# Attention weights: one square over two tiles, the remainders and multiply-adds side by side, another split of halvings and roundings

### Which function is being tuned?

```python
attn, a_scale = fq_act(einsum('bhnd,bhmd->bhnm', q, k) * attn_scale)   # 8-bit levels
x_int = attn / a_scale; x_int = x_int - x_int.max(axis=-1, keepdims=True)
# _int_exp
x_int = maximum(x_int, n * x0_int)
qf = floor(x_int / x0_int)                       # "halvings"
r = x_int - x0_int * qf                          # "remainder"
exp_int = floor((r * (r + b_int) + c_int) * 2.0 ** (n - qf))   # square and power
ratio = exp_int.sum(-1) / exp_int                # logarithm and exponential here
rounds = round_ln(round(ratio)); attn = where(rounds >= 16, 0, 2.0 ** (-rounds))
out = einsum('bhnm,bhmd->bhnd', attn, v)
```

### What was edited?

`rem` becomes one PSUM tensor for both tiles, and ScalarE squares both tiles in one instruction, one step later than before. TensorE's order in a step becomes product with V, both scores, both remainders. The levels come one step later, GpSimd computes the halvings of both tiles in one instruction and VectorE computes none. VectorE rounds 12 of 16 tiles instead of 10: all odd tiles (in the step after that of their scores) and tiles 2, 6, 10 and 14; ScalarE rounds tiles 0, 4, 8 and 12. VectorE's multiply-adds of the two tiles stand next to each other at the end of its step, behind the rounding.

```diff
-            rem = [ps6(f"rem{k}", [P, N]) for k in range(2)]
+            rem = ps6("rem", [P, 2, N])
...
-            LVL, HLV, POW, REM, EXP_, LOG, RATIO, BITS, TRN, WGT, SUM, COPY = 1, 1, 1, 2, 2, 3, 3, 4, 4, 5, 6, 7
-            ON_VECTOR = sorted([2 * n + 1 for n in range(GRP)] + [4, 12])
+            RND, LVL, HLV, POW, REM, EXP_, LOG, BITS, TRN, WGT, SUM, COPY = 1, 2, 2, 2, 2, 3, 4, 5, 5, 6, 7, 8
+            ON_VECTOR = sorted([2 * n + 1 for n in range(GRP)] + [2, 6, 10, 14])
...
                     def halving(i, n):
                         m = (n - HLV) % 2
                         g.wait_ge(s_lev, pair(i, n, HLV) + 1)
-                        wait_from(g, s_rm, tile(i, n, HLV, 0) - 3)
+                        wait_from(g, s_rm, tile(i, n, HLV, 0) - 2)
                         g.sem_inc(s_seen, 1)
-                        g.tensor_scalar(halv[m][:, 0, :], lev[m][:, 0, :], s(MINV), s(MOFF), ALU.mult, ALU.add
-                                        ).then_inc(s_hp, 1)
+                        g.tensor_scalar(halv[m][:, :, :], lev[m][:, :, :], s(MINV), s(MOFF), ALU.mult, ALU.add
+                                        ).then_inc(s_hv, 1)
...
 # tensor engine, order of a step
-                        if on(REM):
-                            remainder(i, n, 0)
-                        if on(0):
-                            scores(i, n, 0)
-                        if on(REM):
-                            remainder(i, n, 1)
                         if on(SUM):
                             weighted(i, n)
                         if on(0):
+                            scores(i, n, 0)
                             scores(i, n, 1)
+                        if on(REM):
+                            remainder(i, n, 0)
+                            remainder(i, n, 1)
...
 # scalar engine
-                    def square(i, n, t):
-                        act.wait_ge(s_rm, tile(i, n, REM, t) + 1)
-                        act.activation(rem[t][:, :], rem[t][:, :], ACT.Square, scale=-1.0, bias=s(SQB)).then_inc(s_sq, 1)
+                    def square(i, n):
+                        act.wait_ge(s_rm, tile(i, n, EXP_, 1) + 1)
+                        act.activation(rem[:, :, :], rem[:, :, :], ACT.Square, scale=-1.0, bias=s(SQB)).then_inc(s_sq, 1)
...
-                        if on(REM):
-                            square(i, n, 0)
+                        if on(EXP_):
+                            square(i, n)
+                        if on(LOG):
+                            log(0)
                         if on(0) and 2 * n not in ON_VECTOR:
                             rounded(i, n, 0)
-                        if on(REM):
-                            square(i, n, 1)
                         if on(LOG):
-                            log(0)
                             log(1)
...
 # vector engine, after the levels (reciprocal moved up, halving dropped)
+                        if on(LOG):
+                            m = (n - LOG) % 2
+                            v.wait_ge(s_e, tile(i, n, LOG, 1) + 1)
+                            v.reciprocal(esum[m][:, 1, :], esum[m][:, 0, :]).then_inc(s_is, 1)
+                        if on(RND):
+                            rounded(i, n, RND, 1)
                         if on(BITS):
...
                         if on(WGT):
...
+                        if on(0) and 2 * n in ON_VECTOR:
+                            rounded(i, n, 0, 0)
+                        if on(EXP_):
+                            exponent(i, n, 0)
+                            exponent(i, n, 1)
```

More of the change, by code:

```diff
@@ L855, in tower_kernel @@
             s_lev = sem6("s2_levels")
-            s_hp = sem6("s2_halvings_by_gpsimd")
             s_hv = sem6("s2_halvings")
@@ L947, in put_v, with power @@
                                     v_scr[ds(bh, 1), :, :].rearrange("a p x -> p (a x)")).then_inc(s_vl[u], 16)
-                    def power(i, n, t, on):
+                    def power(i, n, t):
                         m = (n - POW) % 2
-                        g.wait_ge(s_hp, pair(i, n, HLV) + 1)
                         g.wait_ge(s_hv, pair(i, n, POW) + 1)
-                        if t and on(0):
-                            wait_rounded(g, i, n, 0, 1)
                         wait_from(g, s_e, tile(i, n, POW, t) - 3)
@@ L973, in step @@
                             halving(i, n)
-                            power(i, n, 0, on)
-                            power(i, n, 1, on)
+                            power(i, n, 0)
+                            power(i, n, 1)
                         if n == 1 and not first:
@@ L1002, in _ @@
                         step(ITER - 1, n, lambda lag: True, False, True)
-                    step(ITER, 0, lambda lag: lag > 0, True, True)
+                    for n in range(POW):
+                        step(ITER, n, lambda lag, n=n: n < lag, True, True)
                 @block.tensor
@@ L1008, in remainder @@
                         m = (n - REM) % GRP
[L1009 to L1012, removed]
+                        pe.wait_ge(s_hv, pair(i, n, REM) + 1)
                         wait_from(pe, s_e, tile(i, n, REM, t) - 1)
@@ L1016, in remainder @@
                             cs = slice(c * 512, (c + 1) * 512)
-                            pe.matmul(rem[t][:, cs], ident16[:, :], lev[m % 2][:, t, cs], start=True, stop=False)
-                            ins = pe.matmul(rem[t][:, cs], mident[:, :], halv[m % 2][:, t, cs], start=False, stop=True)
+                            pe.matmul(rem[:, t, cs], ident16[:, :], lev[m % 2][:, t, cs], start=True, stop=False)
+                            ins = pe.matmul(rem[:, t, cs], mident[:, :], halv[m % 2][:, t, cs], start=False, stop=True)
                         ins.then_inc(s_rm, 1)
@@ L1063, in _ @@
                 def _(act):
-                    def square(i, n, t):
-                        act.wait_ge(s_rm, tile(i, n, REM, t) + 1)
-                        act.activation(rem[t][:, :], rem[t][:, :], ACT.Square, scale=-1.0, bias=s(SQB)).then_inc(s_sq, 1)
+                    def square(i, n):
+                        act.wait_ge(s_rm, tile(i, n, EXP_, 1) + 1)
+                        act.activation(rem[:, :, :], rem[:, :, :], ACT.Square, scale=-1.0, bias=s(SQB)).then_inc(s_sq, 1)
                     def rounded(i, n, t):
                         u, q = divmod(2 * n + t, TPB)
-                        if q < 3:
-                            act.wait_ge(s_nb, i * 2 + u + 1)
+                        act.wait_ge(s_nb, i * 2 + u + 1)
                         act.wait_ge(s_sc, tile(i, n, 0, t) + 1)
@@ L1084, in log, with rounded @@
                             act.activation(ex[m][:, t, :], ex[m][:, t, :], ACT.Ln, scale=esum[m][:, 1, t:t + 1]).then_inc(s_ln, 1)
-                        if on(REM):
-                            square(i, n, 0)
+                        if on(EXP_):
+                            square(i, n)
+                        if on(LOG):
+                            log(0)
                         if on(0) and 2 * n not in ON_VECTOR:
                             rounded(i, n, 0)
-                        if on(REM):
-                            square(i, n, 1)
                         if on(LOG):
-                            log(0)
                             log(1)
                             act.wait_ge(s_ln, tile(i, n, LOG, 1) + 1)
-                            wait_from(act, s_rmu, pair(i, n, RATIO) - 1)
+                            wait_from(act, s_rmu, pair(i, n, LOG) - 1)
                             act.activation(rat[m][:, :, :], ex[m][:, :, :], ACT.Exp, scale=-1.0).then_inc(s_r, 1)
                     act.preload_act_table_set("natural_log_exp_and_others")
-                    pipelined(step, act, RATIO)
+                    pipelined(step, act, LOG)
                 @block.vector
                 def _(v):
[L1104 to L1111, removed]
+                    def rounded(i, n, lag, t):
+                        k = (n - lag) % GRP
+                        u, q = divmod(2 * k + t, TPB)
+                        v.wait_ge(s_nb, head(i, n, lag) + 1)
+                        v.wait_ge(s_sc, tile(i, n, lag, t) + 1)
+                        wait_from(v, s_lev, pair(i, n, lag) - 1)
+                        v.tensor_scalar(a16[k % 2][:, t, :], scp[:, :], s(C_ATT), nbst[u][:, q:q + 1],
                                         ALU.mult, ALU.add).then_inc(s_ad, 1)
@@ L1115, in exponent @@
                         m = (n - EXP_) % 2
-                        v.wait_ge(s_sq, tile(i, n, EXP_, t) + 1)
+                        if t == 0:
+                            v.wait_ge(s_sq, pair(i, n, EXP_) + 1)
+                            wait_from(v, s_r, pair(i, n, EXP_) - 1)
                         v.wait_ge(s_p, tile(i, n, EXP_, t) + 1)
-                        if t == 0:
-                            wait_from(v, s_r, pair(i, n, EXP_) - 1)
-                        v.scalar_tensor_tensor(out=ex[m][:, t, :], in0=rem[t][:, :], scalar=s(KAPPA),
```

(1 more changed line is left out.)

### What did one profiled run look like?

How to read it: one execution, slowest core, us unless ns; L and a number is a source line. 1 busy time by engine, 2 the same in 40 slices (tenths; PEclk the granted TensorE clock), 3 DMA queues, 4 the chain that set the end, 5 groups by cost and what they waited for, 6 DMA issues and landing times. The chain is left out here.

```text
span 5167.0 us, 76662 instructions
## 1 busy us (share of the span) xinstructions
PE 4170.7 (81%) x17358; PEld 1615.7 (31%) x17359; DVE 4323.4 (84%) x8540; ACT 3419.9 (66%) x3515; POOL 2031.3 (39%) x2005
## 2 busy tenths in 40 slices
PE   3376787788778888888888888888888626999999
PEld 1122111111112222222222222222222225776678
DVE  6852999999989999999999999999999885435555
ACT  2155444444479999999999999999999832111111
POOL 5000222222245555555555555555555330620045
PEclk9975555555555555555555555555555555999999
DMA  3012000000023333333333333333333315212233
GB/s 57 6 26 49 7 7 7 7 7 7 6 49 81 80 77 81 80 77 81 80 78 80 80 79 79 80 79 78 80 81 77 77 34 160 90 60 77 77 101 97
DMA packets 914558, 324.99 MB, mean 63 GB/s; under 512 B 829109, under 2 KB 900959, under 8 KB 914207
## 3 DMA queue, kind: packets, MB, share of 16 engines
q1 hardware_dynamic: 893000, 283.40, 23.1%
q0 software_dynamic: 21504, 40.93, 3.0%
HBM read 61.52 MB, written 61.36 MB: 24 GB/s over the span
## 5 line engine op out<-in xcount | busy, mean ns | idle before, releaser
L1031 PE MATMUL scp<-st 16*128 16x512 f16 x1536 | 790.2, 615 | 301.9 <-ACT a L1075 168.1
L959 POOL TENSOR_SCALAR pw<-halv 128x1024 int16<-128x1024 f16 x768 | 804.1, 1047 | 537.4 <-DVE halv L1146 326.7
L1121 DVE SCALAR_TENSOR_TENSOR ex<-rem,sc,pw 128x1024 f32<-128x1024 f32 x768 | 978.6, 1274 | 42.5 <-ACT rem L1066 38.6
L1017 PE MATMUL rem<-lev,ident 128*128 128x512 f16 x1536 | 951.3, 619 | 54.8 <-POOL halv L968 31.2
L1018 PE MATMUL rem<-halv,mident 128*128 128x512 f16 x1536 | 973.2, 634 | 0.0
L1084 ACT ACTIVATE ex<-ex,esum 128x1024 f32<-128x1024 f32 x768 | 837.9, 1144 | 0.0
L1066 ACT ACTIVATE rem<-rem,sc 128x1024 f32<-128x1024 f32 x768 | 820.0, 1077 | 20.4 <-PE rem L1018 13.3
L1097 ACT ACTIVATE rat<-ex 128x2048 uint16<-128x2048 f32 x384 | 733.8, 1911 | 19.5
L713 ACT ACTIVATE dab<-sdf 128x1024 f32<-128x1024 f32 x384 | 393.5, 1025 | 510.9 <-PE sdf L691 510.9
L968 POOL TENSOR_SCALAR halv<-lev,sc 128x1024 f16<-128x1024 f16 x384 | 459.1, 1195 | 678.6 <-PE rem L1018 446.7
L1111 DVE TENSOR_SCALAR a<-scp,sc,nbst 128x1024 int16<-128x1024 f32 x480 | 640.9, 1335 | 97.4 <-PE scp L1031 95.9
(11 more groups left out here) (277 smaller groups left out, 5554.8 us busy)
## 6 DMA issues: line engine op xcount, KB each, us to landing
xs_scr<-zero SPq DMA_DIRECT2D x17, 768.0 KB, 6.7
xr<-xs_scr SPq DMA_DIRECT2D x136, 96.0 KB, 1.9
ys_scr<-yo SPq DMA_DIRECT2D x136, 96.0 KB, 1.6
qk_scr<-qk SPq DMA_DIRECT2D x128, 48.0 KB, 1.7
st<-qk_scr SPq DMA_DIRECT2D x96, 64.0 KB, 2.0
st<-qk_scr POOLq DMA_DIRECT2D x96, 64.0 KB, 2.6
trb<-rmu SPq DMA_TRANSPOSE x384, 3.7
x_scr<-xT SPq DMA_DIRECT2D x16, 384.0 KB, 3.5
```

Source lines behind the costliest of these rows:

```text
L959: g.tensor_scalar(pw2[m][:, t, :], halv[m][:, t, :], -128.0, 128.0 * (127 + 1024), ALU.mult, ALU.add).then_inc(s_p, 1)
L1017: pe.matmul(rem[t][:, cs], ident16[:, :], lev[m % 2][:, t, cs], start=True, stop=False)
L1031: ins = pe.matmul(scp[:, c * 512:(c + 1) * 512], stage[u][:, 0, q * P:(q + 1) * P], stage[u][:, 1, c * 512:(c + 1) * 512], start=True, sto ...
L1121: v.scalar_tensor_tensor(out=ex[m][:, t, :], in0=rem[t][:, :], scalar=s(KAPPA), in1=pw2[m][:, t, :].bitcast(BF16), op0=ALU.add, op1=ALU.mu ...
```

### What were the times without the change?

| what | value |
|---|---|
| time, median of 3 runs | 5168.87 us (5167.13 to 5169.77) |
| profiled execution, its own time / span | 5168.69 us / 5167.0 us |
| busy over the span: PE, DVE, ACT, POOL | 4170.7, 4323.4, 3419.9, 2031.3 us |
| stretch 1500 to 3500 us: PE, DVE, ACT, POOL busy | 1758.55, 1908.49, 1979.49, 1090.25 us of 2000 |
| granted TensorE clock in that stretch | 0.50 |
| pairs in that stretch (count of `rmu` instructions) | 290 |
| `rat` exponential over both tiles (128x2048), mean | 1911 ns |

### Did it help?

Run time went up by 8.9%.

The changed kernel takes 5628.84 us (median of 4 runs, 5627.83 to 5629.23) against 5168.0 us before (median of 4 runs): ratio 1.0891, 95% interval 1.0872 to 1.091, so 461 us slower.

The account below looks back on a forecast made before the run. A serial loop through TensorE bounds: 7.6 and 8.65 us alternate, 8.1 us a pair, 1.2 more than before; times 384 pairs +460 us, so 5630 us, range 5480 to 5730.

Parts of the forecast that it names:

- The loop: Changed stage, serial through TensorE: 7.6 us where VectorE rounds tile 0, 8.65 where ScalarE does, alternating to 8.1 a pair.
- The wide square: ScalarE: one square of both tiles, estimated at 1.85 us, replaces two of 1.08 us.
- product with V held TensorE: TensorE, in the serial loop: the product with V needs about 0.45 us before the next can start.
- the faster clock: TensorE was taken to run at half clock; a rise was named only as a way to a faster kernel.
- By busy time alone a pair would need about 6.5 us: Changed stage: ScalarE and VectorE both lose work, so their busy time would allow about 6.5 us, from 6.90.
- the prediction's own terms: ScalarE: square 1.85 for two of 1.08, 0.30 us rounding off; VectorE: 0.58 us halving off, 0.33 rounding added.
- strongest rival: Changed stage: overlapped TensorE waits or a risen clock leave ScalarE and VectorE bounding, 6.5 to 6.6 us; about 5050 us; faster 0.07.
- GpSimd's wide halving ends well before its remainder and costs nothing: GpSimd: the halving of both tiles takes about 2.2 us, ready before the remainder needs it, adding no time.

### Why the time came out as predicted, and which steps of the reasoning did not hold

**Main cause.** The kernel became 461 us slower because its attention-weight stage went from 6.90 to 8.10 us a pair over 384 pairs. Two limits hold it there at once. One is a serial loop through TensorE: the remainders of both tiles, the product with V and the first scores, a rounding of these scores out of the one score buffer (by ScalarE only behind its square and first logarithm), the second scores, and the next remainders. It takes 8.00 us a pair when nothing else limits (measured with GpSimd's arithmetic left out: 5590.57 us). The other is VectorE, whose bits (`rmu`) and mask (`trb`) instructions are stretched from 0.74 and 0.67 to 1.58 and 1.52 us by GpSimd's instructions beside them, so that its own order needs 8.06 us a pair (measured with the remainders cut to one matmul: 5609.94 us, VectorE busy for 2000 of 2000 us). With both taken away the kernel takes 5085.18 us; with only one of them taken away it stays within 39 us of the changed kernel's 5628.84.

**The loop: right in its links, with small errors in its size.** The prediction said that TensorE would stand idle for a rounding between the scores of tile 0 and of tile 1, and that the next remainders could only follow: 7.6 us where VectorE rounds tile 0, 8.65 us where ScalarE does, mean 8.1. With GpSimd's arithmetic left out, the loops whose matmuls all ran at 1.2 GHz took 7.69 and 8.75 us on average, mean 8.22. The wide square took 1.94 us instead of the estimated 1.85, and the product with V held TensorE for 0.55 us instead of 0.45 (2517.59 to 2518.14 us in the changed kernel). The other way, some of the remainders and scores ran at the faster clock, which the sum had at half throughout; over all loops of the stretch the means are 7.40 and 8.60 us, together 8.00. Letting ScalarE round tiles 2, 6, 10 and 14 too made the kernel slower by 160 us, to 5788.81 us and 8.51 us a pair, though it took work off the busiest engine; busy time alone does not explain that, the loop does.

**"By busy time alone a pair would need about 6.5 us": wrong for the kernel as changed.** VectorE was busy for 8.05 us a pair (1988 us by 247 pairs). About 6.5 us hold only while GpSimd is still: VectorE was then busy for 6.44 us a pair and ScalarE for 6.50. The figure does not follow from the prediction's own terms either: 6.83 us of ScalarE before, less 0.31 and 0.30, is 6.2, and 6.58 us of VectorE, less 0.58 and plus 0.33, is 6.3. So the prediction's strongest rival, a kernel of about 5050 us held by ScalarE and VectorE because TensorE's waits cost less than feared, was not to be had by shortening TensorE's loop: leaving out half of the remainder matmuls gave 19 us. It came near (5085.18 us) only when GpSimd's arithmetic was gone as well.

**"GpSimd's wide halving ends well before its remainder and costs nothing": the step that failed.** The prediction looked only at the wait for the halving's result (it took 2.05 us, 2.2 were estimated, and it was in time). What it does to VectorE while it runs was left out. In the trace of the changed kernel the bits instruction started at 2517.25 us under a halving that ran from 2516.31 to 2518.36, and ended at 2518.90; the mask started at 2518.82 under a power of 2518.63 to 2519.80, and ended at 2520.34. Both ended 0.54 us after GpSimd's instruction, and both take 0.69 us with GpSimd still, so they look blocked rather than slowed. The Trainium skill, SBUF — State Buffer, section "SBUF: two separate sides", says that VectorE in a 2-port mode and GpSimd take a shared port pair as an exclusive lock for a whole instruction, and that the loser blocks; these rows agree, by spans of GpSimd that are rough; that bits and mask ran in such a mode is not shown by the trace. Before the change the power of tile 1 waited for the rounding of the second scores (`wait_rounded(g, i, n, 0, 1)`), and bits and mask took 740 and 666 ns. The change dropped that wait and made the halving 2.05 us long instead of 1.20. With a wait put in that holds the powers until the mask is done, the mask took 674 ns again, the bits 1362, and the kernel 5586.75 us. That GpSimd's work is what stretches the two is shown; that a port lock is the mechanism is not, the times only fit it.

**Why the number was still right.** In part by chance. The predicted time rested on the loop alone, at half clock: 8.1 us a pair. At half clock the loop takes 8.22; the faster clock, which the prediction named only as a way to the other side, brought it to 8.00; and VectorE's limit at 8.06, which it did not see, raised it again to 8.10. The loop alone would have given 5590.57 us, inside the stated range but 38 us under what was measured. That the second limit cost so little is chance too: with the loop shortened, it is worth 525 us (5609.94 less 5085.18).

**Left open.** Undoing TensorE's order by itself was not tried: with the remainder of tile 0 ahead of the scores of tile 0 again, the remainder would wait for VectorE's multiply-add, the multiply-add stands behind VectorE's rounding of those scores, and the rounding would wait for scores that stand behind the remainder, a circle. A second buffer for the scores was not tried either. So which of the change's parts could be kept without the loop is not known.

### What carries over to other kernels?

Where two engines hand one buffer back and forth, add up the loop through the orders of both, not the busy times: an engine with 31% of its time free (TensorE here, busy for 1378 of 2000 us) can still set the pace. When one limit is found, ask what would hold the time if it were gone; removing one cause at a time showed 38 and 19 us here, removing both showed 544. And an instruction moved to GpSimd had two prices here, its own length and what it did to VectorE's bits and mask, which run from SBUF to SBUF at the same moment; placing GpSimd's powers beside VectorE's multiply-adds, which read PSUM, by one wait, brought the mask from 1522 back to 674 ns.

### What did the runs show of the hardware that was not expected?

TensorE did less in the changed stage and was granted more clock: busy for 1378 of 2000 us at a mean granted clock of 0.63, against 1759 us at 0.50 (1.2 GHz) before. In the run with GpSimd's arithmetic left out, the eight remainder matmuls from 2505.11 us on started 0.40 to 0.43 us apart; only the last one started 0.29 us after the one before it, and the product 0.21 us after that:

```profile
2507.22 0.63 PE L1014 MATMUL rem<-halv,mident 128*128 128x512 f16 x1
2507.64 0.45 PE L1013 MATMUL rem<-lev,ident 128*128 128x512 f16 x1
2507.93 0.38 PE L1014 MATMUL rem<-halv,mident 128*128 128x512 f16 x1
2508.14 0.55 PE L1041 MATMUL avp<-vst,trb 128*128 128x16 f16 x16
```

Here the clock rose at the seventh of eight remainder matmuls that stood next to each other; before the change they were parted by scores and their waits. It does not rise in every step: from 2529.40 to 2545.70 us of the same run it stayed at 0.50, and in other steps the rise came only in the scores behind the remainders. With half of the remainder matmuls left out the granted clock was 0.50 again. What the clock gave back is an estimate from these loops: 8.22 us a pair at half clock against 8.00 over all, 0.22 us a pair or about 84 us over 384 pairs.

GpSimd's own instructions are stretched as well: a power took 1326 ns in the changed kernel and 1043 ns when it ran beside the multiply-adds, which themselves took 1279 ns there and 1272 ns in the changed kernel.
